# Two-layer block with routed experts: the routing weights travel with the token's row instead of being placed by matmuls

### What is the reference?

```python
xn = _layernorm(x)
s = _L0_attn_ref(xn, ...)                       # causal softmax attention, 16 heads
g = _silu(_L0_ffn_ref(xn, ...))
x = x + s * g
xn = _layernorm(x)
s = _L1_attn_ref(xn, ...)                       # elu/silu linear attention, gated
g = _silu(_L1_ffn_ref(xn, ...))
x = x + s * g

# _L0_ffn_ref
logits = x @ router_weight.T + router_bias
top_val, top_idx = jax.lax.top_k(logits, 4)
top_val = jax.nn.softmax(top_val, axis=-1)
router_scores = zeros.at[arange(T)[:, None], top_idx].set(top_val)
gate_up = einsum('th,ehd->etd', x, gate_up_proj) + gate_up_proj_bias[:, None, :]
...
out = (einsum('etd,edh->eth', (up + 1.0) * glu, down_proj) + down_proj_bias[:, None, :]) * router_scores.T[:, :, None]
out = out.sum(axis=0)

# _L1_ffn_ref
shared = (silu(x @ ws_gate) * (x @ ws_up)) @ ws_down
topw, topi = top_k(softmax(x @ router_w), 4); topw = topw / topw.sum(-1)
routed = einsum('eti,te,eih->th', silu(g) * u, combine, w_down)
```

### What was edited?

- The rows in DRAM become 264 wide: 256 values, the token's four expert numbers and its four weights (`meta`, from `choice_weights`, stored by SyncE). A gather fetches all of it; `xg` moves to another buffer.
- `weight_parts`, `weight_columns` and `place_weights` are gone. For each tile VectorE compares the four expert numbers in a slot's row with the tile's expert and sums the weight that matches (`row_weights`).
- A gather waits for the store of `meta`, and from the fifth tile on also for the `row_weights` of the tile that had its buffer (`lists`, t - 1).
- In layer 0's head the bias loads are issued by ScalarE instead of SyncE, GpSimd splits the biases without waiting for the normalised rows, four dummy matmuls stand in the middle of TensorE's turning of the rows, and the exponentials of the top logits are taken one step earlier.

```diff
-        xn_dram = [nc.dram_tensor(f"xn_rows{n}", (TOK, D), f32, kind="Internal").ap() for n in (0, 1)]
+        xn_dram = [nc.dram_tensor(f"xn_rows{n}", (TOK, ROW), f32, kind="Internal").ap() for n in (0, 1)]
...
-        xg = til[:, 0:1024].rearrange("p (s n) -> p s n", s=4)
...
+        xg = rou[:, 0:4 * ROW].rearrange("p (s n) -> p s n", s=4)
...
# SyncE
-            sp.wait_ge(s_pool, 1)
-            for j in range(3):
-                sp.dma_start(bias_f[32 * j:32 * j + E0, 0:2 * F0], gub0).then_inc(s_bias, 16)
-                sp.dma_start(bias_f[32 * j:32 * j + E0, 2 * F0:], dnb0).then_inc(s_bias, 16)
...
+            def store_meta(s):
+                sp.wait_ge(s.wexp_out, 2)
+                sp.dma_start(xn_dram[s.n].rearrange("(t p) d -> p t d", p=P)[:, :, D:], meta[:, :, :]).then_inc(s.xn_stored, 16)
...
+            store_meta(L[0])
             tile_weights(4)
...
             store_xn(L[1])
+            store_meta(L[1])
# GpSimd
-                ge(po, s.xn_stored, 16 * NTT)
+                po.wait_ge(s.xn_stored, 16 * (NTT + 1))
                 po.wait_ge(s.lists, 1)
 
                 def gather(t):
                     if t >= 4:
                         po.wait_ge(s.xgT_done, t - 3)
+                        po.wait_ge(s.lists, t - 1)
...
             po.wait_ge(s_bias, 96)
-            po.wait_ge(L[0].xn_ready, NTT)
# ScalarE
+            ac.wait_ge(s_pool, 1)
+            for j in range(3):
+                ac.dma_start(bias_f[32 * j:32 * j + E0, 0:2 * F0], gub0).then_inc(s_bias, 16)
+                ac.dma_start(bias_f[32 * j:32 * j + E0, 2 * F0:], dnb0).then_inc(s_bias, 16)
...
-                    if i == 4:
+                    if i == 3:
                         top_exp(s)
...
-                    if t == 0:
-                        ac.wait_ge(s.lists, 3)
+                    ac.wait_ge(s.lists, t + 3)
# TensorE
-            def place_weights(s, i):
-
-                if i == 0:
-                    pe.wait_ge(s.wide_read, NTT)
-                pe.wait_ge(s.ab_ready, NTT + 2 + i)
-                for k in range(TOPK):
-                    mm = pe.matmul(ps[:, 7, D:D + 3 * s.NT], amat[:, i, k, :], wbs[i][:, k, 0:3 * s.NT],
-                                   start=(i == 0 and k == 0), stop=(i == NTT - 1 and k == TOPK - 1))
-                mm.then_inc(s.rank_done, 1)
-
...
                 for i in range(NTT + 1):
+                    if s.n == 0 and i == 4:
+                        dense(4)
                     if i < NTT:
                         turn(s, i)
...
-                    run_tiles(s, [(1, 1, up), (0, 1, turn), (0, 4, experts), (1, 1, weights), (3, 1, first_heads), (3, 1, down)])
+                    run_tiles(s, [(1, 1, up), (0, 1, turn), (0, 4, experts), (3, 1, first_heads), (3, 1, down)])
                 else:
-                    run_tiles(s, [(0, 1, turn), (0, 1, weights), (1, 1, up), (0, 4, experts), (2, 1, turn_h), (3, 1, down)])
+                    run_tiles(s, [(0, 1, turn), (1, 1, up), (0, 4, experts), (2, 1, turn_h), (3, 1, down)])
# VectorE, routing
+                ve.tensor_copy(meta[:, :, 0:TOPK], topi[:, :, 0:TOPK])
...
+                    if i == 4:
+                        choice_weights(s)
...
+                ve.tensor_copy(texf[:, 0:NT], ps[:, 3, 384:384 + NT])
...
+            def choice_weights(s):
+
                 ve.wait_ge(s.wexp_out, 1)
                 link(ve.tensor_reduce(wsum[:, :], wraw[:, :, :], AX.X, ALU.add))
                 link(ve.reciprocal(wsum[:, :], wsum[:, :]))
-                link(ve.tensor_tensor(wtop[:, :, :], wraw[:, :, :], wsum[:, :].unsqueeze(2).broadcast_to([P, NTT, TOPK]), ALU.mult))
-                weight_parts()
...
+                ve.tensor_tensor(meta[:, :, TOPK:], wraw[:, :, :], wsum[:, :].unsqueeze(2).broadcast_to([P, NTT, TOPK]), ALU.mult)\
+                  .then_inc(s.wexp_out, 1)
# VectorE, tiles
+                def row_weights(t, j):
+                    if t == 0:
+                        ve.wait_ge(s.lists, 2)
+                    ve.wait_ge(s.xg_full[t % 4], 16 * (t // 4 + 1))
+                    ve.scalar_tensor_tensor(out=wpick[:, t % 2, :], in0=xg[:, j % 4, D:D + TOPK], scalar=texf[:, t:t + 1], in1=xg[:, j % 4, D + TOPK:],
+                                            op0=ALU.is_equal, op1=ALU.mult, accum_out=wtile[:, t:t + 1]).then_inc(s.lists, 1)
...
-                    run_tiles(s, [(0, 1, weights(s)), (1, 1, gate)])
+                    run_tiles(s, [(1, 1, gate), (0, 1, row_weights)])
                 else:
-                    run_tiles(s, [(0, 1, weights(s)), (2, 1, turned), (1, 1, gate)],
+                    run_tiles(s, [(2, 1, turned), (1, 1, gate), (0, 1, row_weights)],
                               [(0, 8, row_bias(0)), (1, 8, row_bias(1)), (2, 8, row_bias(2)), (5, 8, row_silu), (6, 8, row_shift),
                                (7, 8, row_gain)])
```

More of the change, by code:

```diff
@@ L31 @@
 EPS = 1e-5
-PARTS = 2.0 ** 15
+ROW = 264
 def tiles_needed(experts):
@@ L200, in build_program @@
         wsum = sb("wsum", [P, NTT])
-        wtop = sb("wtop", [P, NTT, TOPK])
+        meta = sb("experts_weights", [P, NTT, ROW - D])
         mcnt = sb("mcnt", [P, NTT * E1], bf16)
@@ L214, in build_program @@
         bcol = sb("bcol", [P, 4, NT0])
-        wq = sb("wq", [P, NTT * TOPK, 3], fp16)
+        texf = sb("tile_experts", [P, NT1])
+        wpick = sb("weights_picked", [P, 2, TOPK])
         wtile = sb("wtile", [P, NT1])
         stk = sb("stk", [P, 2, 2, SEQ])
-        wbs = [a.bitcast(fp16).rearrange("p (k n) -> p k n", k=TOPK)
-               for a in [rou[:, 384 * n:384 * (n + 1)] for n in range(4)] + [til[:, 4096:4480], til[:, 4480:4864]]
-               + [stk[:, n, :, :].rearrange("p w t -> p (w t)")[:, 0:384] for n in range(2)]]
         shift1 = (rou[:, 2048:3072].rearrange("p (t n) -> p t n", t=4), stk.rearrange("p a w t -> p (a w) t"))
@@ L382, in store_xn @@
                     sp.wait_ge(s.xn_ready, i + 1)
-                    sp.dma_start(xn_dram[s.n][i * P:(i + 1) * P, :], xn[:, i, :]).then_inc(s.xn_stored, 16)
+                    sp.dma_start(xn_dram[s.n][i * P:(i + 1) * P, 0:D], xn[:, i, :]).then_inc(s.xn_stored, 16)
             now = [sp.alloc_register(f"weights_of{j}") for j in range(4)]
@@ L475, in gather_tiles @@
                     if s.n == 0 and t == 7:
-                        po.wait_ge(s.lists, 3)
                         po.memset(vst[:, :, :, :, DH:DH + 1], 1.0)
@@ L593, in turn_and_project @@
                     if s.n == 0:
-                        ac.dma_start(xn_dram[0][i * P:(i + 1) * P, :], xn[:, i, :]).then_inc(s.xn_stored, 16)
+                        ac.dma_start(xn_dram[0][i * P:(i + 1) * P, 0:D], xn[:, i, :]).then_inc(s.xn_stored, 16)
                 for i in range(NTT):
                     narrow(s, i)
-                    if i == 4:
+                    if i == 3:
                         top_exp(s)
@@ L653, in tiles @@
                 if s.n == 1:
-                    ac.wait_ge(s.xn_stored, 16 * NTT)
+                    ac.wait_ge(s.xn_stored, 16 * (NTT + 1))
                 run_tiles(s, [(0, 1, turn), (4, 1, weigh), (1, 1, gate)], [(3, 8, row_sigmoid)])
@@ L915, in turn_h @@
                         pe.wait_ge(s.wide_read, NTT)
+                    if t == 0:
+                        pe.wait_ge(s.wide_read, NTT)
                     pe.wait_ge(s.h_ready, t + 1)
@@ L928, in down @@
                         pe.wait_ge(s.y_ready, t - 1)
-                    if t == 1:
-                        pe.wait_ge(s.lists, 3)
                     if t == 0 and s.n == 0:
@@ L941, in down @@
                     mm.then_inc(s.y_done, 1)
-                def weights(t, j):
-                    for i in (((0, 1, 2), (3, 4, 5), (6, 7), ()), ((0, 1, 2), (3, 4), (5, 6), (7,)))[s.n][t] if t < 4 else ():
-                        place_weights(s, i)
                 if s.n == 0:
```

### Where does the old version spend its time?

One profiled execution on the slowest core, in us unless ns is written; L12 is line 12 of the kernel. 1 busy time (PEld: TensorE's weight loads), 2 busy tenths in 40 slices (PEclk: granted clock), 3 DMA queues, 4 the chain that ended last, 5 costly groups with the idle time before them and its releaser, 6 DMA issues.

```text
span 477.0 us, 10572 instructions
## 1 busy us (share of the span) xinstructions
PE 453.9 (95%) x3166; PEld 361.7 (76%) x3166; DVE 351.8 (74%) x1182; ACT 253.9 (53%) x679; POOL 227.6 (48%) x222
## 2 busy tenths in 40 slices
PE   7999999999999998989999799999999998999996
PEld 4755999999999997666766476488888875656685
DVE  5984988888886666779898586887676755454796
ACT  3273333333333336999999424656666654642731
POOL 0704667777773310766760000276667753077720
PEclk9799999999999999899999978999999999999999
DMA  8907988888888871586875640036566699433321
GB/s 268 369 12 243 318 266 268 252 274 267 266 266 251 270 245 68 147 199 170 191 202 148 194 172 1 22 115 179 177 184 180 172 132 131 110 100 102 109 66 66
DMA packets 42549, 85.51 MB, mean 179 GB/s; under 512 B 7008, under 2 KB 27792, under 8 KB 41856
## 3 DMA queue, kind: packets, MB, share of 16 engines
q1 hardware_dynamic: 31456, 60.98, 38.2%
q0 software_dynamic: 9888, 22.82, 22.3%
q10 hardware_dynamic: 1152, 1.05, 0.6%
HBM read 67.25 MB, written 17.56 MB: 178 GB/s over the span
## 4 chain that ended last, share of the span: by engine, by line
PE 74%; ACT 11%; DVE 7%; DMA 4%; issue 2%; DVEq 0%; ACTq 0%
PE ps L905 17%; PE ps L938 14%; PE ps L909 7%; ACT til L667 7%; PE ps L798 6%; PE ps L1086 6%; PE ps L890 5%; DMA til<-xn_rows,gidx 4%; PE ps L1097 3%; PE ps L787 3%; PE ps L1063 2%; PE ps L999 1%; PE ps L773 1%; PE ps L920 1%; PE ps L1156 1%
## 5 line engine op out<-in xcount | busy, mean ns | idle before, releaser
L467 POOL DMA_INDIRECT til<-xn_rows,gidx x110 | 110.8, 1008 | 154.6 <-PE ps L890 74.5
L618 ACT ACTIVATE til<-ps 128x256 f32<-128x256 f32 x110 | 42.2, 384 | 120.7 <-PE ps L890 120.6
L905 PEld LDWEIGHTS ps<-til,experts 128*128 128x128 f32 x752 | 91.1, 192 | 3.9 <-ACT til L618 0.8
L905 PE MATMUL ps<-til,experts 128*128 128x128 f32 x752 | 91.8, 275 | 1.2 <-ACT til L618 0.6
L938 PE MATMUL ps<-experts,til 128*128 (+1 forms) x314 | 88.0, 386 | 0.2
L938 PEld LDWEIGHTS ps<-experts,til 128*128 128x128 f32 (+1 forms) x314 | 50.9, 190 | 9.2 <-issue 3.7
L639 ACT ACTIVATE til<-ps,wtile 128x256 f32<-128x256 f32 x110 | 51.6, 469 | 2.5 <-PE ps L938 2.3
L909 PE MATMUL ps<-experts,til 128*128 x252 | 52.4, 331 | 0.0
L667 ACT ACTIVATE til<-til,mxs 128x128 f32<-128x128 f32 (+1 forms) x128 | 50.0, 463 | 0.0
L890 PE MATMUL ps<-cst,til 128*128 128x128 f32 x220 | 42.7, 275 | 2.3 <-DMA til<-xn_rows,gidx 2.0
L1396 DVE CUSTOM_DVE_ANT_0 til<-ps,cst 128x128 f32<-128x128 f32 (+1 forms) x128 | 37.9, 353 | 6.5 <-PE ps L991 5.5
(11 more groups left out here) (207 smaller groups left out, 852.8 us busy)
## 6 DMA issues: line engine op xcount, KB each, us to landing
experts<-in_gu SPq DMA_DIRECT2D x47, 512.0 KB, 4.9
sorted_rows<-til SPq DMA_DIRECT2D x110, 128.0 KB, 3.8
experts<-in_gu SPq DMA_DIRECT2D x8, 768.0 KB, 5.0
experts<-in_dn SPq DMA_DIRECT2D x4, 1024.0 KB, 11.1
experts<-in_dn SPq DMA_DIRECT2D x8, 384.0 KB, 6.4
til<-xn_rows,gidx POOLq DMA_INDIRECT x110, 4.6
xr<-in_x SPq DMA_DIRECT2D x2, 512.0 KB, 4.1
xn_rows<-xn ACTq DMA_DIRECT2D x8, 128.0 KB, 11.3
```

Of the source, the lines that this page charges most:

```text
L467: po.indirect_dma_start(xg[:, t % 4, :], None, xn_dram[s.n], bass.IndirectOffsetOnAxis(ap=gidx[:, t:t + 1], axis=0))\
L618: ac.activation(xgT[:, j % 2, :, :], ps[:, j % 2, 0:D].rearrange("p (k t) -> p k t", k=KD), ACT.Copy)\
L905: mm = pe.matmul(ps[:, b0, m * P:(m + 1) * P], gw[:, j, k * w + m * P:k * w + (m + 1) * P], xgT[:, j % 2, k, :], start=(k == 0), stop=(k = ...
```

### How fast was the old version?

| | us |
|---|---|
| measured, median of 3 (lowest to highest) | 477.95 (477.79 to 477.99) |
| the profiled execution: its time, its span | 479.45, 477.0 |
| TensorE busy | 453.9 |
| VectorE busy | 351.8 |
| ScalarE busy | 253.9 |
| GpSimd busy | 227.6 |
| gate and up matmuls of layer 0 (L905), first to last start | 43.9 to 184.1 |
| gate and up matmuls of layer 1 (L909), first to last start | 312.7 to 410.6 |
| layer 0, from one tile's gate and up matmuls to the next, in the chain of waits | 2.98 |
| layer 1, from one gather's start to the next, mean of the 19 from 315.92 to 344.29 | 1.49 |

### Did it help?

The edit cost 2.3% of the run time.

| | before | after |
|---|---|---|
| measured, median of 10 runs (lowest to highest), us | 477.97 (474.18 to 480.12) | 490.21 (486.02 to 493.48) |
| ratio, with its 95% interval | | 1.023 (1.0187 to 1.0273) |
| the profiled execution: its time, its span | 479.45, 477.0 | 492.85, 491.0 |
| first turn of a gathered tile, layer 0 | 42.88 | 44.70 |
| gate and up matmuls of layer 0, first to last start | 43.9 to 184.1 | 45.7 to 185.8 |

The medians are over all executions; each ratio, here and further down, is formed without the executions that are over 1.5% above the fastest of their kernel, so it is not the quotient of the medians.

A forecast was written before the change was run, and what follows sets the result against it. Three stages were to feel the change, with TensorE's own matmuls setting the pace elsewhere. The terms -2.5 - 2.5 - 1 + 4 = -2 us gave 476.0 us, range 470.5 to 482.5.

The forecast's parts named there:

- the loop over four buffers: Layer 1's gathers: later release makes the loop 6.4 us, 1.6 us a tile against 1.49 us; 3 us lost over some 30 tiles.
- 1 us more: Layer 1: loss from the late, slow gathers and VectorE's extra load, added to the loop's 3 us to make 4 us.
- The way to slower that was named: Layer 1's last seventeen tiles: 1.75 us added to each slow landing, 0.4 us a tile, 7 us not 1 us; time 482 us.
- The routing of layer 0: Layer 0's routing: the earlier bias split moves part of its collision with VectorE's router steps onto row normalisation; 2.5 us back.
- The first tiles of layer 0: Layer 0's first tiles: without weight columns VectorE no longer reads tile 0's product 2.9 us late; 2.5 us back, dense weight loads considered.
- The head of layer 1: Layer 1's head: loses the weight-column work, but gathers wait for the small store and three more VectorE steps; 1 us back.
- VectorE's extra work: Layer 1: part of the prediction's 1 us for slow gathers and VectorE's load; later an experiment rival, 0.29 us a tile, no chance given.

### Why was the prediction wrong?

The forecast was 476.0 us, a gain of 2 us; the kernel took 490.21 us, 12.2 us more, outside the range that ended at 482.5 us.

**The main cause.** In layer 1 a gather into one of the four buffers may start only when VectorE has picked the weights of the tile that had the buffer, and the pick stands behind the gating of the tile before. That moved the start of a gather from 0.28 us to 2.48 us after the end of TensorE's turn. Landing (from a gather's start until its rows are there, 3.4 us), turn (0.4 us) and release (from the end of the turn to the start of the gather that takes the buffer, 2.5 us) make about 6.3 us for four buffers, 1.6 us a tile with a median landing, where the tiles before followed each other in 1.49 us; measured, the gathers between 330 and 395 us came 1.74 us apart. The stage grew from 97.9 to 112.3 us. With a wait for VectorE's gating in the same place put into the kernel before, and no other part of the change, the stage took 109.0 us and the kernel 490.17 us. With all of the change and eight buffers the stage took 97.4 us and the kernel 476.93 us, the same as before. With the pick ahead of the gating, a release after 1.26 us, it took 100.5 us and 480.87 us. With four buffers, then, the stage goes with the release. Its length is known to some 3 us only: with layer 1 as in the changed kernel, and only the bias split of layer 0 put back, it took 108.7 us.

**The step that failed: the size of this very wait.** The prediction named the loop over four buffers, put it at 6.4 us, 1.6 us a tile against 1.49 us before, for some 30 tiles, and with 1 us more took 4 us for it; the stage lost 14.4 us. A tile cost 0.26 us more (1.74 us against 1.48 us between the same gathers, the 15th to the 52nd) and not 0.1 us, and it did so for over 50 tiles. Of the 14 us by which the time was missed some 10 us lie in this term.

- The release was counted as 1.75 us later. From the turn to the end of the pick it is indeed 1.73 us, but GpSimd starts 0.75 us after VectorE's instruction ends, where it had started 0.28 us after the turn. The release was 2.2 us later, and turn and release together took 2.9 us, not 2.5 us. With the 3.9 us that the prediction took for the landing the loop is 6.8 us, 1.7 us a tile, close to what was measured.
- Those 3.9 us were luck: they are the median of an early window in the kernel before, and the median in the changed kernel is 3.4 us. But the chain of waits runs through slower ones: the landings on it between 340 and 372 us took 3.45, 4.03, 3.66 and 4.36 us, 3.9 us in the mean. With 4.36 us the turn of one tile (362.52 us) and that of the fourth after it (370.35 us) stand 7.8 us apart, nearly 2 us a tile; there GpSimd also took 1.33 us after the pick for a cause that the trace does not show. What such a round loses was not made up: the 35th to 38th gathers start 9.7 to 9.9 us later than before the change, the 39th to 42nd 11.5 us.
- The loss was counted for some 30 tiles. It begins with the first tiles of the stage and grows up to the 55th: 3.1 us at the 13th gather, 7.0 at the 25th, 12.2 at the 43rd, 15.8 at the 55th.

It was right that layer 0, at 2.98 us a tile, has room for the same wait: its stage took 140.1 us against 140.2 us.

The Trainium skill, "DMA: Bandwidth & Descriptors", section "Anatomy of one DMA — SWDGE (gpsimd) path", gives a transfer started by GpSimd a fixed part of about 2.0 us beside bytes over 436 GB/s; for 128 rows of 1056 bytes that would be 2.3 us, an estimate by that page. The traces show more, 2.7 us at the least and 3.4 us in the median; with rows of 1024 and 1056 bytes only, they do not show a fixed part by itself.

**The way to slower that was named.** It put the loss in the last seventeen tiles, 0.4 us each. The place was wrong: of 15.8 us only 3.2 us came after the 47th gather. The landings of the last gathers, 8.0 us before, were 4.6 us after the change, at intervals of about 2 us in both kernels. It fits that the added wait was taken up there by a shorter landing; no run tested it.

**The routing of layer 0: 2.5 us expected, nothing gained.** It was right that the router steps run undisturbed (the add 0.19 us instead of 0.69 us), and right that part of the collision moves; but as much was lost as was gained. The last four rows' normalisation took 4.00 us instead of 1.38 us, 2.6 us lost, and the last router step ended at 22.64 us against 22.05 us. Another 1.2 us went on TensorE: its last counting matmuls came 1.3 us after that step instead of 0.1 us, at a granted clock of 0.52 from 20 to 24 us against 1.00 before. With the split put back behind the rows these were 1.38 us again and the router steps ended at 21.79 us, yet TensorE came no earlier to the first tile (44.87 us against 44.70 us): it ran at 0.50 of its clock from 20 to 24 us and at 0.74 from 24 to 28 us, and its 20 projection matmuls took 6.39 us instead of 4.54 us. The same head executed again moves by over 1 us, so its effect is not resolved. The Trainium skill, "SBUF — State Buffer", section "SBUF: two separate sides", says that a GpSimd instruction and a VectorE instruction that uses the pair of ports shared by both exclude each other: whichever starts first holds the pair to its end while the other waits. The trace fits this: the four rows of 4.00 us lie beside GpSimd's steps of 0.81, 1.63 and 0.82 us, which end at 11.52, 13.24 and 14.12 us, and TensorE takes up the rows 0.21 us later each time, at 11.73, 13.45 and 14.33 us.

**The first tiles of layer 0: 2.5 us expected, 0.1 us gained.** The weight columns did hold VectorE up, and it now reads tile 0's product 0.04 us after it is ready instead of 2.9 us. From the first tile's matmuls to the fourth's it is 8.6 us instead of 9.9 us. But the fifth tile then waits for its weights, whose load is issued at 50.96 us, behind five others, and starts at 58.44 us. The fifth tile's start is then 12.7 us behind the first's, against 12.9 us before. From first to last the stage took 140.1 us against 140.2 us: the gain ran into the next wait by the fifth tile.

**The head of layer 1: 1 us expected.** From the first turn to the first gate and up matmuls it is 1.24 us instead of 2.72 us, while the first turn comes 0.75 us later. The 1.5 us gained less the 0.75 us make some 0.7 us, so the size was about right, and it was swallowed by the loop behind it.

**VectorE's extra work** was the rival of the main cause: 0.29 us a tile for the pick. It costs nothing that these runs can resolve once the loop is out of the way: with eight buffers every pick is made and the ratio is 1.0004 (0.9958 to 1.0049). The wider rows cost nothing visible either: between 314 and 372 us landing took 3.3 to 3.7 us in the median in the four kernels with 1056 bytes and 3.2 and 3.6 us in the two with 1024.

### What carries over to other kernels?

When a change makes one more engine a reader of a prefetched buffer, work out the loop of that buffer first: landing, every reader up to the release, and the start of the next transfer, over the number of buffers, against the pace of the stage. If the sum is above or near that pace, count the slow landings and not the median, and count them over the whole stage. A reader that is behind others in its queue releases the buffer at the end of all of them; put it ahead of them, or give the loop more buffers.

### What did the runs show of the hardware?

- GpSimd started a gather 0.28 us after the end of TensorE's turn as the trace has it, but 0.74 to 0.76 us after the end of the VectorE instruction that released it, whether that was the read of an accumulator or a plain multiplication. How much of the difference lies in the modelled ends of matmuls and how much in the second wait that stands ahead of the gather was not tried.
- The last gathers of layer 1 landed in 8.0 us in the kernel before and in 4.6 us in the kernel after, at about the same interval of 2 us. What makes the difference was not tested.
- The granted clock in layer 0's routing stayed at 0.50 for different times in executions of the same head: from 20 to 24 us it was 0.52, 0.80 and 0.88 in three of them, and the first turn of a gathered tile came at 44.70, 43.40 and 43.14 us.
